# Starting the wide fp32r operands of a four-layer kernel at multiples of 512 bytes

**Trace summary.** One profiled execution on the slowest core, in us unless ns is written; L12 is line 12 of the kernel. 1 busy time (PEld: TensorE's weight loads), 2 busy tenths in 40 slices (PEclk: granted clock), 3 DMA queues, 4 the chain that ended last, 5 costly groups with the idle time before them and its releaser, 6 DMA issues. The chain is left out here.

```text
span 2248.3 us, 32153 instructions
## 1 busy us (share of the span) xinstructions
PE 2218.3 (99%) x11065; PEld 1844.6 (82%) x11065; DVE 1436.8 (64%) x2985; ACT 1043.0 (46%) x1863; POOL 470.2 (21%) x445
## 2 busy tenths in 40 slices
PE   8999999999999999999999999999999999999999
PEld 6778788888999877888888888888877888888887
DVE  7864365646777676777776777777776555555543
ACT  5532210114556566666666666666664233223221
POOL 4432555521111171110000110000142102121000
PEclk9999999999999999999999999999999999999999
DMA  6421321125777693011000110101102223232231
GB/s 227 132 106 52 94 57 33 33 68 216 272 285 273 228 342 126 31 44 32 28 28 28 28 37 19 37 19 37 39 1 93 91 99 103 99 117 84 99 118 52
DMA packets 92171, 219.58 MB, mean 98 GB/s; under 512 B 9568, under 2 KB 30560, under 8 KB 89248
## 3 DMA queue, kind: packets, MB, share of 16 engines
q1 hardware_dynamic: 83824, 191.16, 24.9%
q0 software_dynamic: 8240, 27.01, 4.6%
HBM read 174.35 MB, written 43.78 MB: 97 GB/s over the span
## 5 line engine op out<-in xcount | busy, mean ns | idle before, releaser
L2236 ACT ACTIVATE route_weights<-route_weights,xa_minus_max 128x512 f32<-128x512 f32 x256 | 184.8, 722 | 195.3 <-DVE xa_minus_max L2388 195.2
L2404 DVE TENSOR_TENSOR xa_late_hi<-xa_ps_t,route_wv_hi 128x512 fp32r<-128x512 f32 x256 | 174.9, 683 | 125.1 <-ACT route_wv_hi L2245 125.0
L2174 POOL TENSOR_TENSOR route_kv_lo<-route_rows,route_kv_hi 128x1024 fp32r<-128x1024 f32 x32 | 77.0, 2406 | 706.1 <-ACT route_kv_hi L2210 706.0
L2245 ACT ACTIVATE route_wv_hi<-xa_ps_t 128x512 fp32r<-128x512 f32 x256 | 151.1, 591 | 99.3 <-PE xa_ps_t L2592 68.3
L2388 DVE CUSTOM_DVE_ANT_0 route_weights<-xa_ps_s,route_mask_bias 128x512 f32<-128x512 f32 x256 | 175.6, 686 | 2.7 <-issue 2.1
L2592 PEld LDWEIGHTS xa_ps_t<-ident,route_weights 128*128 128x128 f32 x1024 | 126.3, 140 | 43.2 <-issue 10.2
L2592 PE MATMUL xa_ps_t<-ident,route_weights 128*128 128x128 f32 x1024 | 153.8, 273 | 5.4 <-DVE xa_late_hi L2404 5.4
L2978 ACT ACTIVATE ffn_silu<-ffn_ps_gate,late_scales 128x512 f32<-128x512 f32 x63 | 43.4, 688 | 247.3 <-PE ffn_ps_gate L92 247.3
L90 PE MATMUL xa_ps_p<-route_wv_hi,route_kv_hi 128*128 128x512 f32 x288 | 119.6, 415 | 3.0 <-PEq L1626 1.4
L2784 DVE TENSOR_TENSOR route_kv_lo<-route_weights,route_kv_hi 128x1024 fp32r<-128x1024 f32 x42 | 53.7, 1279 | 101.3 <-ACT route_kv_hi L2779 101.3
L1089 ACT ACTIVATE moe_silu<-moe_ps_gate 128x512 f32<-128x512 f32 x44 | 26.3, 597 | 190.3 <-PE moe_ps_gate L92 190.2
(11 more groups left out here) (571 smaller groups left out, 6583.2 us busy)
## 6 DMA issues: line engine op xcount, KB each, us to landing
route_weights<-in_ffn_w SPq DMA_DIRECT2D x64, 512.0 KB, 3.7
route_weights<-in_expert_w SPq DMA_DIRECT2D x12, 1408.0 KB, 6.6
route_weights<-wd_folded SPq DMA_DIRECT2D x64, 256.0 KB, 2.6
ex_w_raw<-in_expert_w SPq DMA_DIRECT2D x10, 1408.0 KB, 6.5
moe_y<-ex_y SPq DMA_DIRECT2D x39, 256.0 KB, 3.7
route_weights<-in_expert_w SPq DMA_DIRECT2D x12, 768.0 KB, 8.8
ex_w_raw<-in_expert_w SPq DMA_DIRECT2D x11, 768.0 KB, 8.4
route_weights<-in_xa_w SPq DMA_DIRECT2D x16, 512.0 KB, 3.6
```

Of the source, the lines that this page charges most:

```text
L2174: pool.tensor_tensor(kvl[b % 2][:], rawkv[b % 2], f32(kvh[b % 2][:]), ALU.subtract).then_inc(M.kv_ready, 1)
L2236: act.activation(prob[slot][:], prob[slot][:], ACT.Exp, bias=nmx[:, slot:slot + 1], scale=-1.0, accum_out=tot[:, slot:slot + 1]).then_inc( ...
L2245: act.activation(PTh[:, :, tt * P:(tt + 1) * P], psT[tt % 2][:].rearrange("p (k n) -> p k n", k=TT), ACT.Copy).then_inc(M.pt_hi, 1)
L2404: dve.tensor_tensor(PTl[:, :, tt * P:(tt + 1) * P], psT[tt % 2][:].rearrange("p (k n) -> p k n", k=TT), f32(PTh[:, :, tt * P:(tt + 1) * P] ...
```

**Old kernel.**

| | before |
|---|---|
| median of 3 runs | 2247.49 us |
| lowest and highest | 2247.41 and 2248.81 us |
| span of the profiled execution | 2248.3 us |
| TensorE matmul busy | 2218.3 us (99%) |
| TensorE weight load busy | 1844.6 us (82%) |
| VectorE, ScalarE, GpSimd busy | 1436.8, 1043.0, 470.2 us |
| mean granted TensorE clock | 0.999 |

**Computes.**

```python
x = x + _L0_xattn_ref(_layernorm(x), ctx_1024, ...)   # softmax attention of channels (512 x 512 per batch), key width 128
x = x + _L0_ffn_ref(_layernorm(x), ...)               # shared expert (1408) and 8 experts (352), two per token
x = x + _L1_xattn_ref(_layernorm(x), ctx_1024, ...)   # 16 heads of 128, 8 key/value heads, 512 keys
x = x + _L1_ffn_ref(_layernorm(x), ...)               # gated, inner width 2048, with Hadamard rotations
```

**Patch.** The allocator of a stage's tiles now asks for a multiple of 512 bytes where a tile is fp32r and holds 512 or more elements per partition, and for a multiple of 32 otherwise. x and the identity are asked for at multiples of 512 too. The layer norm's statistics and the routing tables are allocated in front of x, and the small tables of the channel attention behind its wide buffers. No instruction is added, taken away or reordered.

```diff
+WORD, ROW = 32, 512
...
     with ExitStack() as top:
-        x = top.enter_context(nc.sbuf_tensor("x", [P, NT, C], F32))
-        ident = top.enter_context(nc.sbuf_tensor("ident", [P, P], F32))
         G = Bag()
-        G.x, G.ident, G.ident_t = x, ident[:], ident
         sb, _, sem = scope(nc, top, "moe")
         G.moe_ln = ln_stat_buffers(sb, sem)
+        sb, _, _ = scope(nc, top, "route")
+        G.slot_token = sb("slot_token", [P, TABLE], I32)
+        G.pos = [sb(f"slot{k}", [P, NT], I32) for k in range(2)]
+        G.weight = [sb(f"weight{k}", [P, NT], F32) for k in range(2)]
+        G.tile_expert = sb("tile_expert", [P, TILES], I32)
+        G.sig = sb("shared_gate", [P, NT], F32)
+        G.any_key = sb("any_key", [P, B], F32)
+        x = top.enter_context(nc.sbuf_tensor("x", [P, NT, C], F32, align_bytes=ROW))
+        ident = top.enter_context(nc.sbuf_tensor("ident", [P, P], F32, align_bytes=ROW))
+        G.x, G.ident, G.ident_t = x, ident[:], ident
...
-            G.slot_token = sb("slot_token", [P, TABLE], I32)
-            G.pos = [sb(f"slot{k}", [P, NT], I32) for k in range(2)]
-            G.weight = [sb(f"weight{k}", [P, NT], F32) for k in range(2)]
-            G.tile_expert = sb("tile_expert", [P, TILES], I32)
-            G.sig = sb("shared_gate", [P, NT], F32)
...
             G.mask_bias = sb("mask_bias", [P, B * S], mybir.dt.bfloat16)
-            G.any_key = sb("any_key", [P, B], F32)
...
 def scope(nc, ctx, name):
     def sb(n, shape, dt):
-        return ctx.enter_context(nc.sbuf_tensor(f"{name}_{n}", shape, dt))
+        operand = dt == F32R and math.prod(shape[1:]) >= C
+        return ctx.enter_context(nc.sbuf_tensor(f"{name}_{n}", shape, dt, align_bytes=ROW if operand else WORD))
...
-        R = ln_buffers(sb, sem, xn=[G.rows[:, i * C:(i + 1) * C] for i in range(2)],
-                       xT=[sb(f"xT_{n}", [P, KC, RING * P], F32R) for n in ("hi", "lo")])
+        xT = [sb(f"xT_{n}", [P, KC, RING * P], F32R) for n in ("hi", "lo")]
...
-        bias = sb("bqk", [P, 2], F32)
...
-        mx = sb("max", [P, NT], F32)
-        nmx = sb("minus_max", [P, NT], F32)
-        tot = sb("total", [P, NT], F32)
-        inv = sb("inverse", [P, NT], F32)
...
         wdz = [sb(f"wd_out{i}", [P, C], F32) for i in range(2)]
+        R = ln_buffers(sb, sem, xn=[G.rows[:, i * C:(i + 1) * C] for i in range(2)], xT=xT)
+        bias = sb("bqk", [P, 2], F32)
+        mx = sb("max", [P, NT], F32)
+        nmx = sb("minus_max", [P, NT], F32)
+        tot = sb("total", [P, NT], F32)
+        inv = sb("inverse", [P, NT], F32)
```

More of the change, by code:

```diff
@@ L10 @@
+import math
 from contextlib import ExitStack
```

**After the run.** The kernel needs nearly the same time, 0.49% less.

The changed kernel takes 2237.06 us (median of 5 runs, 2236.55 to 2239.58) against 2248.81 us of the kernel before beside it (5 runs, 2247.41 to 2250.38): ratio 0.9951, 95% interval 0.9940 to 0.9961. It is faster by 11.75 us, about half a per cent.

The account below looks back on a forecast made before the run. The prediction took TensorE to bound the kernel almost everywhere, so only time between its matmuls could be won. It summed 2247.5 us less about 1 us for aligned loads to 2246 us, between 2215 and 2257.

Parts of the forecast that it names:

- the fast rival: 512-column matmuls, mostly cross attention: alignment takes 6 ns off each, 18 us plus perhaps 4 us, 2225 us; faster 0.41.
- the likeliest case: Whole kernel: start remainders cost nothing, only loads gain, 2247.5 less about 1 us; within 0.2% 0.42.
- That speaks against a price for the remainder of the moving operand: Small expert tiles: moving operand passes remainders 256, 128, 0 and 384, spacing stays 0.160 us, so its remainder seemed free.
- The 6 ns there look like something that cross attention does beside the matmuls, not like its addresses.: Cross attention, 0.233 us a matmul against the shared expert's 0.227: the excess was put down to other work, not addresses.
- The remainders themselves: Start addresses modulo 512 before the change: shared expert 224, sparse experts 256, cross attention 256 and 288, load buffers 160.
- 3,072 x 6 ns: Twelve groups of 256 512-column matmuls, each 6 ns faster if alignment pays: 18 us.
- Loads into aligned buffers: Weight and row buffers, first 30 us: aligned loads could shorten TensorE's 6.7 us of idling by 1 us at most.
- Equal remainders that meet other engines' accesses: Half of the 3,072 matmuls: streams meet other engines more often, another 6 ns each, 9 us, 2257 us; slower 0.17.

**Why the prediction was right in its range and wrong in its reason.**

The main cause of the 11.75 us: when TensorE goes from operands of one start remainder to operands of another, the next matmuls come more slowly, in a train of uneven distances from start to start, and the change gave all wide fp32r operands the same one. For a difference of 32 bytes this is six to eight matmuls at each change in the final feed-forward, 66 ns for the two changes of a step of 36 matmuls. The remainder that counts is taken modulo 256 here, since a difference of 256 cost nothing (2237.60 us); between the two groups of buffers no larger one was tried. With one 480-byte pad in the kernel before, which only brought the cross attention's and the final feed-forward's own buffers from remainder 416 to the 384 of the tiles that they work with, the kernel took 2235.14 us against 2249.10 us. With those buffers alone at 32 in the changed kernel and all else at 0, it took 2248.72 us.

- **2246 us, 2215 to 2257, no change likeliest (0.42) and faster almost as likely (0.41).** The time, 2237.06 us, lies in the range because the range reached down to the fast rival, not because the reasoning for the likeliest case held. That case was wrong by 9 us: faster by 0.49%, not within 0.2%.
- **"That speaks against a price for the remainder of the moving operand"**, read from small expert tiles that kept 0.160 us a matmul while that remainder moved. For a remainder that stays this was right: the shared expert ran at 0.227 us a matmul at remainder 352 and does so at 0, and with x and every wide fp32r tile at 416 the kernel still took 2238.70 us.
- **"The 6 ns there look like something that cross attention does beside the matmuls, not like its addresses."** This is the step that failed; the 6 ns are those by which a 512-column matmul of cross attention (0.233 us) is slower than one of the shared expert (0.227 us). Bringing the odd buffers from 416 to 384, and nothing else, shortened cross attention from 923.9 to 912.75 us, 9.4 us of it beyond the stretch at half the clock, and its distances between 512-column matmuls from 232.2 to 228.7 ns: the larger part of the 6 ns was the addresses. Only the standing remainder had been tested, not its change from one operand to the next. Cross attention mixed tiles at 384 with tiles at 416 in its scores, its weighted sums and its output product, and the shared expert had all its tiles at one remainder. The small expert tile, whose slices of the moving operand go on by 1,408 bytes, does change, by 128 modulo 256 at every third matmul. But no run has it without these changes, and its distances swing between 158 and 162 ns with a period of six matmuls, that is of two changes; an average of 0.160 us could not show that a change is free.
- **The remainders themselves** (224, 256, 288, 160) were counted from byte 0, while the first free byte is 16,512; all were 128 too low. Their differences were right, and it was on these that the time hung.
- **The fast rival: alignment takes those 6 ns away after all, 18 us in cross attention and 4 in the first attention.** Its direction was right and its sizes were not: cross attention gave about 7.0 us (923.9 to 915.2, less an estimated 1.7 us that a stretch at 1.2 GHz, with a mean granted clock of 0.89 over 15 us, cost before), the first attention about 1.2 us, and the 3.8 us of the final feed-forward were not in the sum. Of the 3,072 x 6 ns not all came back, since transposes set off trains too: some 2,800 distances between 512-column matmuls of cross attention (without the first behind each group of transposes, some 310 ns) fell from 232.2 to 229.5 ns on average, and reach 226.7 ns only from the eleventh matmul behind a group of transposes on. Before, that place still showed 232 to 234 ns, as further changes of remainder lay in between.
- **Loads into aligned buffers, 1 us at most.** The changed kernel with the last two stages' own buffers at 32 had aligned loads and no stretch at 1.2 GHz up to the end of the first attention; it got there 1.3 us earlier (132.7 against 134.0 us). Loads were not separated from matmuls there; some 350 distances between 512-column matmuls of that stage fell from 233.3 to 228.8 ns in that kernel, 1.6 us, which is enough for all of it.
- **Equal remainders that meet other engines' accesses, the way to a slower kernel.** Nothing of it was seen: with all at one remainder every distance of a feed-forward step without transposes was at the even pace of 226.7 ns, though VectorE was as busy as before (284.7 and 284.6 us in the final feed-forward).

The Trainium skill's page "SBUF — State Buffer", section "SBUF: two separate sides", says that TensorE, ScalarE and VectorE's own port pair never wait for anyone at SBUF. The traces fit this for TensorE: VectorE and ScalarE were busy for 654.4 and 588.5 to 589.0 us of cross attention in both kernels, and the feed-forward's trains came and went with the remainders alone. The Trainium skill's page "SBUF — State Buffer", section "Operand start alignment", asks for a start at a multiple of the element size, 4 bytes for fp32. All remainders here keep that rule, and the 11.75 us lie within what it allows.

The loss also comes where the weights keep their remainder. In the feed-forward weights and moving operand change at once, but in the weighted sums of cross attention (the values as weights, the probabilities as moving operand) the kernel before kept all weights at 384, while the moving operand went from its high part at 384 to its low part at 416 and back within each product. Over 60 runs of twelve such matmuls their distances were 236, 229 and 232 ns over and over up to the eleventh, where the changed kernel was back at 226.7 ns. With the low part 128 bytes away from the high part they were 236, 234 and 230 ns: where every product brings two changes, 128 cost as much as 32.

Three things stay open. In the weighted sums, the moving operand's changes were not separated from its difference to the weights within one matmul, and a change of the weights alone was not tried. The kernel with the single pad was 2.5 us shorter in cross attention (912.75 us) than the changed one (915.2 us); its transposes' operands stood at 288 and 128, and its pace was back at 226.7 ns from the eighth matmul behind the transposes instead of the eleventh. With every wide fp32r tile at 416, and with those two stages' own buffers at 256 and all else at 0, the transposes' operands had the remainder of the matmuls around them modulo 256, and the pace was back at the eleventh as in the changed kernel; but that these starts are the reason was not tried alone. And why a change slows TensorE at all, no run shows.

**What to carry to other kernels.**

Where TensorE is the bound and has no idle time left, look at the distances from start to start over a whole repeating step: an excess that comes in trains points at what changes there, and an average over the stage hides it. Give the tiles that TensorE uses in turn one common start modulo 256; which one made no difference to the feed-forward step among those tried (0, 384 and 416), and one pad ahead of the odd group did it here. When an address effect is tested on an old trace, ask separately for the price of a place and for the price of a change, and count addresses from the allocator's real first byte.

**What the runs showed of the hardware that was not expected.**

- A change of the operands' start remainder by 32 bytes puts the next 512-column fp32r matmuls at distances between 224 and 236 ns instead of 226.7, eight of them at one change of a feed-forward step and six at the other, 66 ns in all; 53 ns for a difference of 64, 20 ns for 128, 0 for 256 and for equal remainders, be they 0, 384 or 416.
- In weighted sums whose moving operand alone goes back and forth within each product, distances stay at 229 to 237 ns for a difference of 32 and at 230 to 236 ns for 128.
- A group of transposes (matmuls against the identity) sets off such a train even where all remainders are equal: 231.5, 233.6 and 233.2 ns at the second to fourth matmul behind it in cross attention, back at 226.7 ns at the eleventh.
- A kernel that is 99% TensorE busy still held 0.5% in matmuls that the page shows, for the costliest group of the down product, as 395 instead of 391 ns: such groups hide it, as a matmul's recorded duration overlaps with the next one's (0.39 us recorded, 0.227 us from start to start).
